# Mixing expert outputs by diagonal matrices on TensorE, and another order of routing work in the front

## The edit

The mixes of batches 1 to 3 leave DVE: ACT builds for each of their tiles and each of the two ranks a diagonal matrix of the weights (`row_diag`), PE multiplies it with the loaded rows into PSUM (`mix_rows`), and DVE adds the PSUM tile to `x1` (`add_rows`, `add_last`). For the last batch the products go on accumulating in the banks of `shared_down`, so that `add_z` falls away there. The rows of batches 2 and 3 are loaded from ACT's queue instead of SP's. In the front, `prefix`, `slots`, `choose`, `round_ctx`, `shared_mul` and `down_lo` come in another order, and one split of step 14 (`LO_AT`) is done in step 5.

```diff
-LO_AT = {-1: 1, **{s: 2 - s % 2 for s in range(RAW)}, **{s: 1 for s in range(RAW, E - 1)}}
+LO_AT = {-1: 1, **{s: 2 - s % 2 for s in range(RAW)}, RAW - 3: 2, **{s: 1 for s in range(RAW, E - 2)}}
...
+        w_diag = hi_raw[:, 0:(NT - 2) * TOPK * P].rearrange("p (i k m) -> p i k m", i=NT - 2, k=TOPK)
...
+        rows_ps = {1: bank[0], 2: bank[1]}
+        last_ps = [bank[4], bank[6]]
... (SP)
-            for b in range(B):
+            for b in range(2):
                 sp.dma_start(y_buf[:, b, :, :, :].rearrange("p h k d -> p (h k d)"), y_rows[b]).then_inc(y_loaded[b], 16)
... (ACT)
+            def row_diag(b):
+                for i in (2 * b, 2 * b + 1):
+                    for k in range(TOPK):
+                        last = a.activation(w_diag[:, i - 2, k, :], ident[:, :], ACT.Copy, scale=weight[:, i, k:k + 1])
+                last.then_inc(diag_made, 1)
...
-            for n in range(LAST_BATCH, SHK * B):
-                shared_silu(n)
+            shared_silu(LAST_BATCH)
+            shared_silu(LAST_BATCH + 1)
+            for k in range(YSLOT):
+                act.wait_ge(y_scattered[k], 16 * len(range(k, MAXT, YSLOT)))
+            for b in range(2, B):
+                act.dma_start(y_buf[:, b, :, :, :].rearrange("p h k d -> p (h k d)"), y_rows[b]).then_inc(y_loaded[b], 16)
+            act.wait_ge(weights_made, 1)
+            row_diag(1)
+            shared_silu(LAST_BATCH + 2)
+            row_diag(2)
+            row_diag(3)
... (DVE)
+            def add_rows(b):
+                dve.wait_ge(rows_mixed, b)
+                dve.wait_ge(z_added, b + 1)
+                xb = x1[:, 2 * b:2 * b + 2, :].rearrange("p h d -> p (h d)")
+                v.tensor_tensor(xb, xb, rows_ps[b][:, :], ALU.add).then_inc(mixed, 2)
+
+            def add_last(h):
+                dve.wait_ge(rows_mixed, B - 1 + h)
+                xi = x1[:, NT - 2 + h, :]
+                v.tensor_tensor(xi, xi, last_ps[h][:, h * D:(h + 1) * D], ALU.add).then_inc(mixed, 1)
...
             round_x(2)
+            round_ctx(3)
             slots(0)
-            round_ctx(3)
+            shared_mul(0)
             attend(2)
             attended_moments(2)
-            shared_mul(0)
+            choose(1)
             round_x(3)
-            choose(1)
             shared_mul(1)
+            slots(1)
             attend(3)
             attended_moments(3)
             shared_mul(2)
-            slots(1)
             choose(2)
             slots(2)
             shared_mul(3)
-            down_lo(0)
+            down_lo(0, 1)
             add_z(0)
             choose(3)
-            down_lo(1)
+            down_lo(2)
             slots(3)
-            down_lo(2, 3, 4)
+            down_lo(3, 4)
...
             mix(0)
-            mix(1)
-            mix(2)
-            add_z(B - 1)
-            mix(B - 1)
+            add_rows(1)
+            add_rows(2)
+            add_last(0)
+            add_last(1)
... (PE)
+            def mix_rows(b, h, to, first):
+                for k in range(TOPK):
+                    last = mm(to[:, h * D:(h + 1) * D], w_diag[:, 2 * b + h - 2, k, :], y_buf[:, b, h, k, :],
+                              start=(first and k == 0), stop=(k == TOPK - 1))
+                return last
...
             shared_up(2)
+            prefix(1)
             attention(3)
             turn_t(4)
             turn_t(5)
-            prefix(1)
             gate_logits(4)
             gate_logits(5)
             shared_up(3)
+            prefix(2)
             shared_down(0)
             turn_t(6)
             turn_t(7)
-            prefix(2)
             gate_logits(6)
             gate_logits(7)
+            shared_up(4)
             prefix(3)
-            shared_up(4)
             shared_up(5)
...
             shared_down(B - 1)
+            for b in range(1, B - 1):
+                pe.wait_ge(diag_made, b)
+                pe.wait_ge(y_loaded[b], 16)
+                mix_rows(b, 0, rows_ps[b], True)
+                mix_rows(b, 1, rows_ps[b], True).then_inc(rows_mixed, 1)
+            pe.wait_ge(diag_made, B - 1)
+            pe.wait_ge(y_loaded[B - 1], 16)
+            for h in range(2):
+                mix_rows(B - 1, h, last_ps[h], False).then_inc(rows_mixed, 1)
```

More of the change, by code:

```diff
@@ L195, in build @@
         mixed, out_stored = sem("mixed"), sem("out_stored")
+        weights_made, diag_made, rows_mixed = sem("weights_made"), sem("diag_made"), sem("rows_mixed")
         dve_link, pool_link = sem("dve_link"), sem("pool_link")
@@ L679, in soft_weights @@
                 link(v.reciprocal(total, total))
-                link(v.tensor_tensor(weight, soft[:, :, E:E + TOPK], total.unsqueeze(2).broadcast_to([P, NT, TOPK]), ALU.mult))
+                v.tensor_tensor(weight, soft[:, :, E:E + TOPK], total.unsqueeze(2).broadcast_to([P, NT, TOPK]), ALU.mult) \
+                    .then_inc(weights_made, 1)
+            def add_rows(b):
[7 more added lines that the diff above has]
+                v.tensor_tensor(xi, xi, last_ps[h][:, h * D:(h + 1) * D], ALU.add).then_inc(mixed, 1)
             def mix(b):
                 tiles = (2 * b, 2 * b + 1)
+                dve.wait_ge(weights_made, 1)
                 dve.wait_ge(y_loaded[b], 16)
@@ L884, in shared_down @@
                         m, w0 = SHC[k], DC * SUP + k * D
-                        last = mm(z_ps[:, h * D:(h + 1) * D], h_plain[0:m, sh_slot(SHK * b + k), h * P:(h + 1) * P],
-                                  sw[0:m, w0:w0 + D], start=(k == 0), stop=(k == SHK - 1))
+                        last = mm((z_ps if b < B - 1 else last_ps[h])[:, h * D:(h + 1) * D], h_plain[0:m, sh_slot(SHK * b + k), h * P:(h + 1) * P],
+                                  sw[0:m, w0:w0 + D], start=(k == 0), stop=(k == SHK - 1 and b < B - 1))
                 last.then_inc(sd_done, 1)
```

## What the kernel has to compute

```python
x = x + einsum('bmk,bkn->bmn', fp8(layernorm(x)), fp8(ctx))     # + mask
t = layernorm(x)
scores = softmax(t @ gate_w.T)
weights, indices = top_k(scores, 2)
y = sum over experts e of swiglu(t, w1[e], w3[e], w2[e]) * (weight of e for this token)
z = swiglu(t, sw1, sw3, sw2)                                    # shared expert, 352 wide
x = x + y + z
```

## Where the time went without the edit

| | before |
|---|---|
| median of 3 runs | 157.32 us (157.15 to 157.39) |
| the profiled execution | 156.51 us, its span 154.8 us |
| busy: PE, DVE, ACT, POOL | 119.8, 111.9, 95.0, 86.1 us |
| share of the chain that ended last | PE 52%, DVE 23%, issue 7%, POOL 6%, DMA 5%, ACT 4% |
| `mix` in the chain (L689) | 4%; loads of `y_pairs` 2% |
| PE's granted clock, 40 slices of 3.87 us | `9999999999998579999999999999999999999996` |

### One profiled run, no edit

The page is one execution under the profiler, slowest core; times in us unless marked ns, Lnnn a source line. Parts: engine busy times, 40 slices in busy tenths (PEclk is TensorE's granted clock), DMA queues, the critical chain, the costliest instruction groups (busy, mean ns, idle before and its releaser), DMA issues.

```text
span 154.8 us, 2762 instructions
## 1 busy us (share of the span) xinstructions
PE 119.8 (77%) x737; PEld 101.0 (65%) x737; DVE 111.9 (72%) x319; ACT 95.0 (61%) x261; POOL 86.1 (56%) x119
## 2 busy tenths in 40 slices
PE   0266024996995899889999999988999999887710
PEld 0124012874884678666687899978999999875500
DVE  1977899869956949967898899994656555413694
ACT  3343972961758769787875667774667776665000
POOL 6799604208367776287757778885455555561000
PEclk9999999999998579999999999999999999999996
DMA  5899999999999992452134347443433210002963
GB/s 176 271 386 387 319 331 320 254 404 397 403 395 397 403 349 84 132 62 56 48 91 128 103 135 168 137 114 105 121 91 76 79 48 5 0 0 67 373 244 132
DMA packets 21359, 30.14 MB, mean 195 GB/s; under 512 B 7288, under 2 KB 15676, under 8 KB 21216
## 3 DMA queue, kind: packets, MB, share of 16 engines
q1 hardware_dynamic: 17328, 24.68, 47.3%
q0 software_dynamic: 4016, 5.29, 12.5%
HBM read 20.43 MB, written 13.33 MB: 218 GB/s over the span
## 4 chain that ended last, share of the span: by engine, by line
PE 52%; DVE 23%; issue 7%; POOL 6%; DMA 5%; ACT 4%; DVEq 0%; POOLq 0%; SPq 0%; ACTq 0%
PE bank L1001 14%; PE bank L872 8%; PE bank L990 4%; PE bank L1014 4%; PE bank L979 4%; DVE x L689 4%; PE bank L885 4%; DVE r L560 2%; DMA lo_raw<-y_pairs 2%; PE bank L1032 2%; PE bank L1028 2%; PE bank L1031 2%; PE bank L1029 2%; PE bank L1030 2%; PE bank L857 2%
## 5 line engine op out<-in xcount | busy, mean ns | idle before, releaser
L326 POOL DMA_INDIRECT y_pairs<-mx,ints x31 | 35.0, 1128 | 21.7 <-ACT mx L503 12.5
L872 PE MATMUL bank<-r,sw 128*128 128x256 f32 (+1 forms) x96 | 26.8, 433 | 2.7 <-DVE h_plain L604 2.7
L1001 PE MATMUL bank<-w_hi,xT 128*128 (+1 forms) x92 | 24.0, 342 | 1.1 <-DVE w_lo L590 1.1
L872 PEld LDWEIGHTS bank<-r,sw 128*128 128x128 f32 (+1 forms) x96 | 19.3, 209 | 7.7 <-DVE h_plain L604 3.9
L308 POOL DMA_INDIRECT x_slots<-r x16 | 16.3, 1020 | 9.7 <-issue 5.0
L488 ACT ACTIVATE q_ctx<-bank 128x176 f32<-128x176 f32 x31 | 9.8, 317 | 15.3 <-PE bank L1001 12.4
L320 POOL DMA_INDIRECT x_slots<-r,ints x14 | 14.7, 1047 | 7.0 <-issue 3.7
L779 DVE TENSOR_TENSOR q_ctx<-q_ctx,bank 128x176 f32<-128x176 f32 x31 | 10.4, 337 | 10.4 <-ACT q_ctx L488 9.7
L392 ACT ACTIVATE r<-x,small 128x256 f32<-128x256 f32 x16 | 8.7, 593 | 14.3 <-POOL small L300 14.3
L1001 PEld LDWEIGHTS bank<-w_hi,xT 128*128 128x128 f32 x92 | 14.9, 189 | 1.5 <-issue 1.3
L1001 PE MATMUL bank<-w_lo,xT 128*128 (+1 forms) x46 | 14.8, 322 | 0.0
(11 more groups left out here) (139 smaller groups left out, 306.6 us busy)
## 6 DMA issues: line engine op xcount, KB each, us to landing
lo_raw<-weights_dram SPq DMA_DIRECT2D x16, 480.0 KB, 11.9
x_slots<-lo_raw SPq DMA_DIRECT2D x1, 4144.0 KB, 23.3
xg<-x_slots SPq DMA_DIRECT2D x31, 128.0 KB
hi_raw<-weights_dram SPq DMA_DIRECT2D x16, 128.0 KB, 12.1
lo_raw<-y_pairs SPq DMA_DIRECT2D x4, 512.0 KB, 5.0
sw<-shared_dram SPq DMA_DIRECT2D x1, 1088.0 KB, 8.7
x<-x_dram SPq DMA_DIRECT2D x4, 256.0 KB, 2.9
r<-context_dram SPq DMA_DIRECT2D x2, 512.0 KB, 6.6
```

The source lines that it names most:

```text
L326: pool.indirect_dma_start(y_dram, bass.IndirectOffsetOnAxis(ap=dest_of[:, j:j + 1], axis=0), yo[:, j % YSLOT, :], None, bounds_check=TOPK ...
L872: last = mm(up_ps[n % 2][0:m, part * S:(part + 1) * S], sw[:, w0:w0 + m], xT_all[:, b, c, :], start=(c == 0), stop=(c == DC - 1))
L1001: last = mm(to, half[:, n % 2, c * P:(c + 1) * P], wt[:, bass.ds(e * row + c * UP, UP)], start=(q == 0), stop=(q == 3 * DC - 1))
```

## Expected

The prediction took POOL, issuing the rows of `place` one after another, to bound the kernel in the front. It summed 157.32 + 1.0 (front) - 1.1 (middle) + 0.85 (end) = 158.1 us, range 156.2 to 160.2.

## Timing with the edit

Change in run time: +2.2%.

| | before | after |
|---|---|---|
| median | 157.31 us (157.15 to 157.39) | 160.72 us (160.1 to 161.28) |
| ratio to before | | 1.0223 (95% interval 1.0200 to 1.0247) |
| span of the profiled execution | 154.8 us | 158.4 us |
| busy: PE, DVE, ACT, POOL | 119.8, 111.9, 95.0, 86.1 us | 127.3, 108.7, 98.6, 87.5 us |

The account below looks back on a forecast made before the run.

Parts of the forecast that it names:

- plus 1.0 us in the front: Front: `slots(1)` and `round_ctx(3)` moved ahead make POOL's places end about 1.65 us later; less the slack, 1.0 us lost.
- minus 1.1 us in the middle: Middle: the last `up_lo` moves from step 14 to 13, so PE no longer waits 1.11 us for it.
- plus 0.85 us at the end: End: PE's 24 records after `shared_down(3)` need 5.33 us; with the last add DVE ends at 153.4, not 152.52.
- The rival of the prediction: Front: POOL's places keep their times and the 0.6 us of slack is gained, 156.5 us; no separate chance given.
- a possibility of up to 2 us: Front: a long wait of PE before `shared_up(8)` could lower its granted clock there and add up to 2 us.
- The gain of the front: Front: earlier `prefix(1)`, `prefix(2)` and `shared_up(4)` fill PE's idle time, but everything meets again at `spill_ready`; no size given.

## Review

### Why the prediction was wrong

The prediction said slower, 158.1 us with a range of 156.2 to 160.2, from three terms: plus 1.0 us in the front, minus 1.1 us in the middle, plus 0.85 us at the end. The kernel took 160.72 us. The direction was right, and so was the gain in the middle. The two losses were each too small by more than a microsecond: the end's, because the sum took the loaded rows to be there when PE wanted them, and the front's, because it left PE's lower clock out.

**The main cause.** The change brings two losses of about equal size, which its one gain covers only in part. With the new end alone the kernel took 159.08 us instead of 157.09, plus 2.0 us. With the new order of the front alone it took 159.49, plus 2.4 us. With the moved weight split (`LO_AT`) alone it took 156.08, minus 1.0 us. The sum, 3.4 us, is what the whole change cost (160.72 against 157.31); with intervals of half a microsecond to one on each part, so close a match is in part luck.

**The end: 0.85 predicted, 2.0 measured.** The step was that PE's twelve float32 products, 0.222 us for each of their 24 records, follow straight on `shared_down(3)` and end after DVE's old mixes. That part held. With all four loads of rows on SP's queue, PE's 24 records began at once and took 5.34 us, and the kernel took 157.88 us against 157.09, plus 0.8 us. What failed is the premise that the rows would be there. The change loads the first two batches from SP's queue and the other two from ACT's. With both queues PE waited 1.25 us for the second batch, which landed 6.9 us after its issue, and the kernel took 1.2 us more than with one queue. The second queue added little bandwidth: from 142 to 148 us the DMA engines moved 348 GB/s with the new end alone, 323 with all its loads on SP's queue, and 348 in the kernel before. It let batches that are wanted last share it with those that are wanted first; ACT even issued the first of its loads 0.24 us ahead of SP. How much of the 1.2 us is the sharing and how much this earlier issue was not tried apart. The Trainium skill has this rule in "DMA: Bandwidth & Descriptors", section "Queues, rings and completion order": each transfer engine takes turns between the queues that have work for it. These runs agree with it: the first batch's mixes began 4.7 us after its issue with two queues and 3.8 us with one. The prediction priced the issue from ACT's queue at nothing and did not ask what its transfers would do to the first ones.

**The front: 1.0 predicted, 2.4 measured.** The step was that work moved forward on DVE (`slots(1)`, `round_ctx(3)`) makes `attend(3)` late, with it the norm roots on POOL and the fourth place, and at the end `spill_ready`, which waits for all places. That held, and so did its size. Less the 0.3 us that this execution owed to its first load, `shared_mul(1)` came 0.7 us late (predicted 0.75, for `round_ctx(3)` ahead of `slots(0)`), `attend(3)` and the fourth place 1.5 us late (predicted 1.65, with 0.9 for `slots(1)`), and `spill_ready` waited 0.93 us for the places, which it had not before. The rival of the prediction, places that keep their times, falls with that. What failed is the sum, which left PE's clock out; it was named as a possibility of up to 2 us and priced at nothing. PE waited 2.44 us before `shared_up(8)`, and those eight records, at a granted clock of 0.65, then took 2.90 instead of 1.97 us. With four idle products put into that wait, in the kernel with the front order alone, the same records began at the same time as without them (66.30 and 66.34), ran at a granted clock of 1.00 and took 1.97 instead of 2.72 us, the first transpose of an expert's activations came 1.14 us earlier, and the ratio to before fell from 1.0145 to 1.0065. So about 1.2 us of the front is the clock, and 1.0 to 1.2 us the late places, near the 1.0 predicted. The profile before had the warning: PE was idle from 48.4 to 51.0 us, and the granted clock was 0.50 from 51.6 to 55.5. The Trainium skill says in "TensorE: Matmul & The Clock Gate", section "Part 1: The HAM clock gate", that activity releases the clock, and rest takes it back. The runs agree with it at this place, with 0.65 after a rest of 2.4 us. They do not agree everywhere: in the same execution the clock was 0.67 from 44 to 48 us behind waits of at most 0.6 us.

With `slots(1)` and `round_ctx(3)` put back, and all else of the new front kept, PE's order too, the kernel took 157.35 us against 156.97. So these two moves are what loses most of the front's time, and PE's order is not. The places still ended 1.0 us later than before, since another path took over: `shared_mul(0)` still stood ahead of `attend(2)`, and in that execution PE's counts and a norm root on POOL came late. The 0.6 us that `spill_ready` had to spare took up most of it, and PE's wait shrank to 1.50 us, behind which the products ran at full speed. The two moves were not tried one at a time.

**The gain of the front was none.** The earlier `prefix` and `shared_up(4)` did fill PE's wait at 48 to 51 us, and the clock drop behind it vanished (in this execution there is another one at 44 to 48 us; the new front order by itself ran there at 1.00, and its fourth place came no sooner). It bought nothing, since the places on POOL ended later, not sooner, and all meet at `spill_ready`. Some 15 us later there is now a low clock under work on which the expert steps do wait.

**The middle: 1.1 predicted, 1.0 measured.** With the moved split alone the kernel took 156.08 us against 157.09. PE's wait of 1.11 us for the last split of weights went, and the additional split at step 5 cost only 0.2 us at the second tile with split weights.

### What to carry to other kernels

Ahead of moving work forward on an engine that runs in order, follow the slowest chain that starts behind it, here the indirect DMAs of POOL. A wait of PE that grows (here from 0.54 to 2.44 us) is to be priced with the products behind it at the lower clock too, not as its length alone. Loads that are wanted first should not share the DMA engines with later ones from a second queue; here all of them from one queue, in the order in which they are wanted, took 1.2 us less.

### What the runs showed of the hardware

Additional products on PE made a kernel faster: 1.9 us of useless work inside a wait saved about 1.2 us, since the products behind it ran at the granted clock of 1.00 instead of between 0.50 and 0.73. After a rest of 1.50 us, in the front with two moves put back, `shared_up(8)` took 1.97 us as before. The length of the last rest alone does not tell: with the whole change the granted clock was 0.50 from 43.4 to 46.4 us, with waits of 0.6 us and less since 39 us, and this delayed nothing that the places show: the fourth came at 46.41 there and at 46.56 with the front order alone, where the clock was 1.00.

Issuing two of four loads from a second queue delayed the second batch of the first queue until nearly all four had landed: with the end alone, PE could start on it at 148.81 us with two queues and at 147.39 with one, though it was issued at about the same time.
